# Two-layer diffusion transformer: value chunks of the context first, the last two feed-forward outputs turned by token tile, waits already reached left out, and new orders

## The chip, the cores and the metric

The program runs on the 8 cores of one Trainium2 chip. Each core computes one of the 8 batch elements with its own copy of all weights; nothing passes between cores. The metric is the time in microseconds (us) of one execution on the slowest core. TensorE is called PE, VectorE DVE, ScalarE ACT, GpSimd POOL, and SyncE, which only issues transfers here, SP.

## The reference, cut to what matters

Two transformer layers follow one another. `x` is 224 tokens by 512 for each batch element, the context 750 rows by 512; there are 16 heads of 32. The second layer has biases, a normalised context, gates, and a tanh GELU.

```
def layer(x, cond, ctx):
    xn = adaln(x, cond)                      # p = 0 (layer 0) or 3 (layer 1)
    q, k, v = split(xn @ Wqkv)               # layer 0: rope on q and k
    x = x + softmax(q k^T / sqrt(32)) v @ Wo           # layer 1: times a gate
    q = (norm(x)) @ Wq                       # p = 1 or 4; layer 0: rope
    k, v = ctx @ Wk, ctx @ Wv                # layer 0: rope on k; layer 1: ctx normalised
    x = x + softmax(q k^T / sqrt(32)) v @ Wco
    xn = adaln(x, cond)                      # p = 2 or 5
    h = gelu(xn @ W1 + b1)                   # 2048 wide
    return x + (h @ W2 + b2)                 # layer 1: times a gate
```

## The kernel before, in words

**Stages.** Six stages p = 0 to 5: own attention (0, 3), cross attention (1, 4), feed-forward (2, 5). Beside them the context keys (`fc`, 4 groups of 4 heads, 2 column halves each) and context values (`vc`, 6 tiles of 125 rows) of each layer are projected; they don't depend on `x`, so they can be laid anywhere before the cross attention that reads them. The program starts with those of layer 0.

**Precision by three passes.** Each projection in fp32r is done as high by high, low by high and high by low parts (`three_passes`, lines 65 to 69). So each 128x512 chunk of a weight is loaded by a DMA (256 KB), its high part is made by ACT (`wh`, `cwh`: lines 1095, 1101) and its low part by DVE or POOL (`wl`, `cwl`: lines 834, 839 on DVE, 1242, 1247 on POOL). Likewise each context tile that arrives transposed (250 KB, `cx`) is split by ACT (`cxh`, line 1125) and DVE (`cxl`, line 923).

**What one unit needs.** A unit `fc` multiplies one weight chunk with 374 or 376 context columns, so its first half needs context tiles 0 to 2, its second half tiles 3 to 5: 12 matmuls. A unit `vc` multiplies one context tile with all four value chunks: 12 matmuls of 512 columns. Layer 0's keys then go through rope on DVE (`cm`, `cs`, `cd`, `cfl`: lines 972 to 995), and are stacked by DMA (`kf`, line 609).

**Feed-forward.** `u` (line 67 with x) makes one of 16 slices of 128 hidden columns, `gu` and `ul` (lines 1208, 1210, 1059) GELU and split it, and `dn` adds its part of the output for the two token tiles of 112 rows: 6 matmuls, the three of tile 0 first. The two outputs stay in two PSUM banks through all 16 slices. After the last, DVE adds each tile to the residual (`r`: line 1074, with the gate in line 1072), and in stage 5 SP writes it out.

**What sets the order.** Nothing is scheduled while the program is built. `ORDER` holds a string for each engine, one letter for each event (the letters are in `LETTERS`); the n-th letter of a kind is the n-th event of that kind in `queues()`. Letters that the text uses on PE: `F` key projection of the context, `V` value projection of the context, `x` transposes of `x`, `f` own projection, `k` stacking, `m` score maxima, `s` scores, `a` attention output, `y` output projection, `u` and `D` the feed-forward, and `z`, a matmul of the selector into a free bank whose result nobody reads (line 809). `BANK_TABLE` names the PSUM bank of each PE unit, and `WL_ENGINES`, `CWL_ENGINES`, `XL_ENGINES` which low parts DVE (V) and which POOL (P) makes. Chunks are loaded in the order of `main_stream()` and `ctx_stream()` into 11 and 7 raw slots, each load after the user of the slot's last chunk.

**Waits.** Every event waits for semaphore counts; counts only rise. On PE each unit waits for its operands and, in `claim`, for its bank to be free, whether or not PE has already waited for that count. Where an instruction has more waits than it can hold, instructions that only wait stand ahead of it.

```
def claim(e, i=0):
    for free in bank_free(e, i):
        pe.wait_ge(*free)
    return bank(e, i)
```

## Time and profile before

| what | us |
|---|---|
| median of 3 runs | 424.74 (424.32 to 427.18) |
| profiled execution, whole time | 425.73 |
| its slowest core (3), first to last instruction | 423.9 |
| its other cores | 418.0 to 422.7 |

The profiled execution's whole time is 1.8 us longer than the span of its slowest core; and it is 1.0 us above the median of the runs. Shares and rows are of core 3 unless another is named. A busy matmul in a row is longer than the distance to the next one, since matmuls overlap: what a unit costs PE is read from the distance of starts. "PEclk" is the granted clock as a share of full speed.

### The profile page before, as it was taken

The page shows a single profiled execution, that of the slowest core. Times are in us where ns is not written, and L with a number is a line of the kernel's source. Part 1 is how long each engine was busy: PE and PEld are TensorE (multiplying, and loading weights), DVE is VectorE, ACT ScalarE, POOL GpSimd, SP SyncE. Part 2 cuts the span into 40 slices and gives each one's busy share as a digit, 9 for nine tenths or more (in the row PEclk, how much of TensorE's full clock was granted, in tenths as well). Part 3 has the DMA queues.
Part 4 walks back from the last instruction along what each step waited for, and adds up shares of the span by engine and source line. Part 5 has one row for each costly group of instructions (what it writes and reads, how often), then busy time and mean ns, then how long its engine had stood idle before and what let it go on. Part 6 is the DMA issues. An engine that isn't in the chain of part 4 may idle for free.

```text
span 423.9 us, 9011 instructions; the slowest of 8 cores (418.0 to 423.9 us)
## 1 busy us (share of the span) xinstructions
PE 393.2 (93%) x3169; PEld 321.8 (76%) x3169; DVE 325.4 (77%) x776; ACT 268.9 (63%) x551; POOL 134.4 (32%) x135
## 2 busy tenths in 40 slices
PE   0999999988799999999799999999999999989995
PEld 0977988756567777898778798887887777778893
DVE  3695999989998999774668778897699886546363
ACT  6353785772566888356666299975387667267660
POOL 3112670034201193323213363006163100317560
PEclk9988999999998999999899999999999999999999
DMA  7959677676966800428788955920573600326631
GB/s 204 325 165 199 215 179 162 177 230 149 229 191 152 221 2 2 97 75 202 204 281 265 254 161 144 282 74 2 170 187 115 145 2 2 101 74 196 182 96 43
DMA packets 33211, 65.23 MB, mean 154 GB/s; under 512 B 4272, under 2 KB 5040, under 8 KB 33168
## 3 DMA queue, kind: packets, MB, share of 16 engines
q1 hardware_dynamic: 33168, 64.67, 55.9%
q8 instruction: 26, 0.43, 0.5%
q14 instruction: 17, 0.14, 0.1%
HBM read 56.51 MB, written 3.53 MB: 142 GB/s over the span
## 4 chain that ended last, share of the span: by engine, by line
PE 76%; DVE 11%; DMA 5%; issue 3%; ACT 2%; POOL 1%; SPq 0%; DVEq 0%; ACTq 0%
PE ps L67 16%; PE ps L69 15%; PE ps L68 15%; PE ps L770 7%; PE ps L788 6%; PE ps L744 6%; PE ps L791 5%; DMA sb_raw<-main 4%; DVE sb_shift L1010 2%; PE ps L677 2%; PE ps L759 1%; DVE sb_res L1074 1%; PE ps L748 1%; DMA sb_ctx_raw<-ctxt 1%; POOL sb_rs L1234 1%
## 5 line engine op out<-in xcount | busy, mean ns | idle before, releaser
L1242 POOL TENSOR_TENSOR sb_w_lo_parts<-sb_raw,sb_w_hi_parts 128x512 fp32r<-128x512 f32 x76 | 100.0, 1337 | 213.9 <-ACT sb_w_hi_parts L1095 213.8
L1095 ACT ACTIVATE sb_w_hi_parts<-sb_raw 128x512 fp32r<-128x512 f32 x112 | 66.1, 627 | 21.5 <-DMA sb_raw<-main 17.8
L1186 ACT ACTIVATE sb_pt<-ps 125x448 f32<-125x448 f32 (+1 forms) x128 | 61.5, 548 | 14.1 <-PE ps L770 11.3
L67 PE MATMUL ps<-sb_xh,sb_w_hi_parts 128*128 128x224 f32 x224 | 62.7, 280 | 5.2 <-POOL sb_xl L1265 2.6
L1010 DVE TENSOR_REDUCE sb_shift<-ps 112x1 f32<-112x376 f32 x128 | 61.4, 538 | 5.2 <-PE ps L744 4.9
L69 PE MATMUL ps<-sb_xh,sb_w_lo_parts 128*128 128x224 f32 x224 | 62.0, 277 | 0.0
L68 PE MATMUL ps<-sb_xl,sb_w_hi_parts 128*128 128x224 f32 x224 | 61.9, 276 | 0.0
L67 PEld LDWEIGHTS ps<-sb_xh,sb_w_hi_parts 128*128 128x128 f32 x224 | 43.4, 194 | 8.1 <-issue 4.4
L770 PE MATMUL ps<-sb_qst,sb_kstc 99*125 99x224 f32 (+1 forms) x256 | 42.7, 285 | 1.6 <-ACT sb_qst L1178 1.2
L834 DVE TENSOR_TENSOR sb_w_lo_parts<-sb_raw,sb_w_hi_parts 128x512 fp32r<-128x512 f32 x36 | 28.4, 797 | 20.4 <-ACT sb_w_hi_parts L1095 20.2
L68 PEld LDWEIGHTS ps<-sb_xl,sb_w_hi_parts 128*128 128x128 f32 x224 | 43.5, 194 | 0.7
L69 PEld LDWEIGHTS ps<-sb_xh,sb_w_lo_parts 128*128 128x128 f32 x224 | 43.6, 194 | 0.0
L770 PEld LDWEIGHTS ps<-sb_qst,sb_kstc 99*125 99x125 f32 (+1 forms) x256 | 36.2, 189 | 6.6 <-ACT sb_qst L1178 2.1
L744 PE MATMUL ps<-sb_kstc,sb_qst 96*112 96x376 f32 x128 | 37.2, 363 | 1.1 <-ACT sb_qst L1163 0.5
L791 PE MATMUL ps<-sb_pt,sb_ones 125*32 125x224 f32 (+1 forms) x512 | 36.1, 353 | 0.0
L67 PE MATMUL ps<-sb_ch,sb_cw_hi_parts 128*128 128x374 f32 (+1 forms) x64 | 23.0, 359 | 11.9 <-DVE sb_cl L923 11.5
L1178 ACT ACTIVATE sb_qst<-ps 3x448 fp32r<-3x448 f32 x32 | 16.9, 536 | 18.6 <-PE ps L759 18.1
L744 PEld LDWEIGHTS ps<-sb_kstc,sb_qst 96*112 96x112 f32 x128 | 20.9, 177 | 8.1 <-issue 6.0
L1042 DVE RECIPROCAL sb_rec<-ps 128x224 f32<-128x224 f32 x16 | 24.8, 1549 | 2.6 <-PE ps L791 2.6
L67 PE MATMUL ps<-sb_w_hi_parts,sb_qst 128*112 128x512 f32 x64 | 25.5, 398 | 0.7 <-DVE sb_qst L1059 0.7
L68 PE MATMUL ps<-sb_w_lo_parts,sb_qst 128*112 128x512 f32 x64 | 25.2, 394 | 0.0
L69 PE MATMUL ps<-sb_w_hi_parts,sb_qst 128*112 128x512 f32 x64 | 25.2, 394 | 0.0
(134 smaller groups left out, 874.9 us busy)
## 6 DMA issues: line engine op xcount, KB each, us to landing
sb_raw<-main SPq DMA_DIRECT2D x160, 256.0 KB, 4.8
sb_kstc<-sb_srck SPq DMA_DIRECT2D x48, 93.8 KB, 3.4
sb_kstc<-kflat SPq DMA_DIRECT2D x12, 375.0 KB, 7.4
sb_raw<-ctxw SPq DMA_DIRECT2D x16, 256.0 KB, 7.0
kflat<-sb_srck SPq DMA_DIRECT2D x4, 750.0 KB, 6.2
sb_ctx_raw<-ctx SPq DMA_DIRECT2D x2, 768.0 KB, 10.6
sb_ctx_raw<-ctxt SPq DMA_DIRECT2D x6, 250.0 KB, 6.5
sb_row_bias<-rows SPq DMA_DIRECT2D x4, 256.0 KB, 5.6
```

Source lines behind the costliest of these rows:

```text
L67: pe.matmul(out, a_hi, b_hi, start=first, stop=False)
L68: pe.matmul(out, a_hi, b_lo, start=False, stop=False)
L69: return pe.matmul(out, a_lo, b_hi, start=False, stop=last)
L744: mm = pe.matmul(to[0:TP, 0:HALF], qst[0:STACK, g % 2, j, q * TP:(q + 1) * TP], kstc[0:STACK, g % 3, j, c0:c0 + HALF], start=True, stop=True)
L770: mm = pe.matmul(to[0:kp, k * N:(k + 1) * N], keys[0:STACKM, g % (3 if cross else 2), j, kt * kp:(kt + 1) * kp], qst[0:STACKM, g % 2, j, : ...
L788: pe.matmul(to[HD * j:HD * (j + 1), 0:N], vals[0:kp, kt, HD * h:HD * (h + 1)], probs(p, g, c)[:, j, k, :], start=(kt == 0), stop=(kt == ti ...
L791: mm = pe.matmul(to[HD * j:HD * (j + 1), N:2 * N], ones[0:kp, 0:HD], probs(p, g, c)[:, j, k, :], start=False, stop=(kt == tiles - 1), skip ...
L834: dve.tensor_tensor(lo, raw(i), f32(hi), ALU.subtract).then_inc(s.w_lo_dve, 1)
L1010: dve.tensor_reduce(shift[:, u // 4, u // 2 % 2, to:to + 1], b[0:TP, 0:HALF], AX.X, ALU.max).then_inc(s.max_free, 1)
L1095: act.activation(split_chunk(c)[0], raw(i), ACT.Copy).then_inc(s.w_hi, 1)
L1186: act.activation(probs(p, g, c)[:, j, :, :], bank(("s", p, g, c, j))[0:kp, 0:2 * N].rearrange("p (a n) -> p a n", a=2), ACT.Exp, scale=SCA ...
L1242: pool.tensor_tensor(lo, raw(i), f32(hi), ALU.subtract).then_inc(s.w_lo_pool, 1)
```

## The change

1. `ctx_stream()` loads layer 0's four value chunks first, then its four key chunks; layer 1's value chunks come after its first two key chunks, as before. PE's order begins with the value projection of tile 0 instead of a key projection.
2. `turns()`: in `dn` the last two slices (14 and 15) are no longer done slice by slice but token tile by token tile: tile 0 of both, then tile 1 of both. `y` is not changed by it (its number of last units is 0).
3. `need()`: PE leaves out each wait whose count it has already waited for. The unread pause matmul in layer 0's value projections is left out for tile 0.
4. All five orders, the banks and the division of low parts are new. PE has 47 `z` instead of 35, DVE 36 + 4 = 40 low parts `wl` instead of 36, POOL 72 instead of 76. DVE loses one `xl` to POOL.

```diff
 def ctx_stream():
-    return [c for layer in range(2) for c in
-            [("fc", layer, 0), ("fc", layer, 1)] + [("vc", layer, k) for k in range(KT)] + [("fc", layer, 2), ("fc", layer, 3)]]
+    values = [[("vc", layer, k) for k in range(KT)] for layer in range(2)]
+    keys = [[("fc", layer, g) for g in range(NG)] for layer in range(2)]
+    return values[0] + keys[0] + keys[1][:2] + values[1] + keys[1][2:]
...
     PE="""
-FzzzFFFVVVxVxVffffkkFkkFmmmmVkkkkfmmtfsfftFFssskmmkkktvsvtmmmmsskskkkatmmmtmssattsssssszaayyyyzzzzzzzzzzzxzxzzzfffkkmmmmmmmzzkkmmmmmmmmftmmmmsmmstmmmm
+VFFVVxVxVVzzffzffkkkfmkFmmkFkkmfkFtmmtvmmssFsfktzskfkkFstmsmmvsmkksFkktamssmmtzmatsszsstassyazyzyyzzzzzzzzzzzzxxzzzzzfffzkkmzmmzmmzmmmmmfmmmzmzmzkkmzmm
...
-CWL_ENGINES = "VPPPVVPPPPPPPVVP"
-XL_ENGINES = "PPPVPVVVVVPV"
+CWL_ENGINES = "VVVVPPPPPPPPVPPP"
+XL_ENGINES = "PPPVPVVVPVPV"
...
 def narrow(e):
 
-    return int(e[:2] == ("vc", 0))
+    return int(e[:2] == ("vc", 0) and e[2] > 0)
+
+
+def stage_units(kind):
+
+    return KT if kind == "y" else FC
+
+
+def turns(e):
+
+    n, last = stage_units(e[0]), dict(y=0, dn=2)[e[0]]
+    if e[2] < n - last:
+        return [(e[2], i) for i in range(TT)]
+    j = TT * (e[2] - n + last)
+    return [(k, i) for i in range(TT) for k in range(n - last, n)][j:j + TT]
...
+            reached = {}
+
+            def need(signal, count):
+                if reached.get(signal.name, 0) < count:
+                    pe.wait_ge(signal, count)
+                    reached[signal.name] = count
+
             def claim(e, i=0):
                 for free in bank_free(e, i):
-                    pe.wait_ge(*free)
+                    need(*free)
                 return bank(e, i)
...
-                    _, p, f = e
-                    pe.wait_ge(s.g_lo, at(("ul", p, f)))
-                    pe.wait_ge(*chunk_ready(e))
-                    hi, lo = split_chunk(e)
-                    for i in range(TT):
-                        to = claim(e, i) if f == 0 else bank(("dn", p, 0), i)
+                    _, p, j = e
+                    for f, i in turns(e):
+                        need(s.g_lo, at(("ul", p, f)))
+                        need(*chunk_ready(("dn", p, f)))
+                        hi, lo = split_chunk(("dn", p, f))
+                        to = claim(e, i) if j == 0 else bank(("dn", p, 0), i)
```

PE at the start of the program, before: a unit of the first key chunk on 374 columns (context tiles 0 to 2).

```order
L67 MATMUL ps<-sb_ch,sb_cw_hi_parts 128x374
L68 MATMUL ps<-sb_cl,sb_cw_hi_parts 128x374
L69 MATMUL ps<-sb_ch,sb_cw_lo_parts 128x374
L67 MATMUL ps<-sb_ch,sb_cw_hi_parts 128x374
L68 MATMUL ps<-sb_cl,sb_cw_hi_parts 128x374
```

The same place now: `sb_cw_*` is still the weight chunk, but it is the value weight, and the context tile 0 (`sb_ch`, `sb_cl`) is the other operand. Twelve such rows stand there, and then the key units.

```order
L67 MATMUL ps<-sb_cw_hi_parts,sb_ch 125x512
L68 MATMUL ps<-sb_cw_lo_parts,sb_ch 125x512
L69 MATMUL ps<-sb_cw_hi_parts,sb_cl 125x512
L67 MATMUL ps<-sb_cw_hi_parts,sb_ch 125x512
L68 MATMUL ps<-sb_cw_lo_parts,sb_ch 125x512
```

The first unit needed three context tiles and one chunk; now it needs one tile and, one after the other, four chunks. The two key units stand second and third, and need tiles 0 to 2 and 3 to 5.

DVE at the start, before, after its memsets: L839 is the low part of a context weight chunk, L923 that of a context tile, L972 to L987 rope of the keys, L875 the statistics of `x`.

```order
L839 TENSOR_TENSOR sb_cw_lo_parts<-sb_raw,sb_cw_hi_parts 128x512
L923 TENSOR_TENSOR sb_cl<-sb_ctx_raw,sb_ch 128x4x125 x6
L972 TENSOR_TENSOR sb_gate<-ps,sb_sin 128x374
L974 TENSOR_TENSOR ps<-ps,sb_cos 128x374
L981 STREAM_SHUFFLE sb_fcs<-sb_gate 128x374
L987 TENSOR_TENSOR ps<-ps,sb_fcs 128x374
L972 TENSOR_TENSOR sb_gate<-ps,sb_sin 128x376
```

The same place now (the lines have moved: L952 is the old L923, L868 the old L839, L904 to L910 the old L875 to L881, L876 the old L847, the products with a modulation chunk).

```order
L952 TENSOR_TENSOR sb_cl<-sb_ctx_raw,sb_ch 128x4x125
L868 TENSOR_TENSOR sb_cw_lo_parts<-sb_raw,sb_cw_hi_parts 128x512 x4
L904 BN_STATS sb_st<-sb_res 112x6
L906 BN_AGGR sb_mv<-sb_st 112x2
L910 TENSOR_SCALAR sb_xa<-sb_res,sb_mv,sb_rs 112x512
L952 TENSOR_TENSOR sb_cl<-sb_ctx_raw,sb_ch 128x4x125
L904 BN_STATS sb_st<-sb_res 112x6
L906 BN_AGGR sb_mv<-sb_st 112x2
L952 TENSOR_TENSOR sb_cl<-sb_ctx_raw,sb_ch 128x4x125
L876 ISA sb_raw,sb_mod_raw<-sb_raw,sb_cond_row 128x512
```

Tile 0's low part comes first, the others are spread between the statistics of `x` and the modulation products, and the first rope (L1001 now) stands behind all of those. SP's order agrees: value chunk 0, tile 0, value chunks 1 to 3, a modulation chunk, key chunk 0, `x` (512 KB), tiles 1 and 2, two modulation chunks, `cond`, another one, tiles 3 to 5; cos and sin (375 KB each), which stood between the tiles, are behind the four modulation chunks that follow.

## Rows read from the trace of the kernel before

**Rows 1.** The page's busy times; the waits of PE, longest first.

```profile
PE 393.2 (93%) x3169; PEld 321.8 (76%) x3169; DVE 325.4 (77%) x776; ACT 268.9 (63%) x551; POOL 134.4 (32%) x135
...
PE ps L67 <- DVE sb_cl L923: 11.5, 1, 11.5
```

**Rows 2.** Windows of core 3: PE, PEld, DVE, ACT, POOL busy; PEclk, DMA, GB/s.

```profile
0.00:10.00 10.00, 0.00 (x0) 0.00 (x0) 2.62 (x5) 6.92 (x15) 3.85 (x13) 1.00 0.78 199
10.00:20.00 10.00, 8.47 (x33) 8.37 (x34) 6.18 (x13) 3.56 (x8) 0.88 (x1) 1.00 0.98 321
...
60.00:80.00 20.00, 19.19 (x134) 16.85 (x132) 19.48 (x60) 13.76 (x30) 2.55 (x2) 1.00 0.67 162
80.00:100.00 20.00, 18.61 (x207) 13.28 (x206) 18.46 (x44) 13.77 (x31) 5.63 (x5) 1.00 0.71 197
100.00:120.00 20.00, 15.68 (x91) 11.75 (x90) 18.84 (x51) 7.98 (x16) 4.99 (x8) 1.00 0.94 224
```

**Rows 3.** The first 30 us on ACT: start, us, instruction, [idle before it <- what ended that].

```profile
6.64 0.62 ACT L1125 ACTIVATE sb_ch<-sb_ctx_raw 128x500 fp32r<-128x500 f32 x1 [1.67 <-DMA sb_ctx_raw<-ctxt]
...
12.15 1.24 ACT L1125 ACTIVATE sb_ch<-sb_ctx_raw 128x500 fp32r<-128x500 f32 x2 [1.80 <-DMA sb_ctx_raw<-ctxt]
```

**Rows 4.** The same stretch on DVE.

```profile
7.88 0.69 DVE L839 TENSOR_TENSOR sb_cw_lo_parts<-sb_raw,sb_cw_hi_parts 128x512 fp32r<-128x512 f32 x1 [6.53 <-ACT sb_cw_hi_parts L1101]
8.49 3.52 DVE L923 TENSOR_TENSOR sb_cl<-sb_ctx_raw,sb_ch 128x500 fp32r<-128x500 f32 x4
```

**Rows 5.** PE: the first key unit, the second, the last of four; a value unit.

```profile
11.53 0.65 PE L67 MATMUL ps<-sb_ch,sb_cw_hi_parts 128*128 128x374 f32 x1 [11.53 <-DVE sb_cl L923]
...
17.78 0.33 PE L69 MATMUL ps<-sb_ch,sb_cw_lo_parts 128*128 128x376 f32 x1
...
22.93 0.33 PE L69 MATMUL ps<-sb_ch,sb_cw_lo_parts 128*128 128x376 f32 x1
...
40.00 0.40 PE L67 MATMUL ps<-sb_cw_hi_parts,sb_ch 128*125 128x512 f32 x1
40.23 0.39 PE L68 MATMUL ps<-sb_cw_lo_parts,sb_ch 128*125 128x512 f32 x1
```

**Rows 6.** Groups on DVE: busy us, mean ns, idle before.

```profile
L834 DVE TENSOR_TENSOR sb_w_lo_parts<-sb_raw,sb_w_hi_parts 128x512 fp32r<-128x512 f32 x36 | 28.4, 797 | 20.4 <-ACT sb_w_hi_parts L1095 20.2
L847 DVE CUSTOM_DVE_ANT_0 sb_raw<-sb_raw,sb_cond_row 128x512 f32<-128x512 f32 x24 | 15.6, 681 | 0.0
```

**Rows 7.** Windows in which the granted clock was lower: core 3, then core 4.

```profile
24.00:38.00 14.00, 14.00 (x54) 10.31 (x53) 10.11 (x30) 7.21 (x9) 2.03 (x4) 0.81 0.62 153
...
112.00:118.00 6.00, 5.86 (x19) 4.92 (x20) 5.87 (x15) 3.18 (x5) 0.82 (x1) 0.51 0.64 239
```

**Rows 8.** ACT in layer 0's feed-forward.

```profile
203.63 1.30 ACT L1095 ACTIVATE sb_w_hi_parts<-sb_raw 128x512 fp32r<-128x512 f32 x2 [3.11 <-DMA sb_raw<-main]
...
214.35 1.33 ACT L1095 ACTIVATE sb_w_hi_parts<-sb_raw 128x512 fp32r<-128x512 f32 x2 [2.67 <-DMA sb_raw<-main]
```

**Rows 9.** The chain that ended last: shares by engine, then of 340 to 352 us one piece.

```profile
PE 76%; DVE 11%; DMA 5%; issue 3%; ACT 2%; POOL 1%; SPq 0%; DVEq 0%; ACTq 0%
...
341.44 0.58 PE ps L744 x3
```

**Rows 10.** The idle time of the weight loads for which the profile shows no cause.

```profile
PEld ps L744 <- issue: 6.0, 20, 0.5
```

**Rows 11.** The chain at the end of layer 0's feed-forward, and of the program.

```profile
235.55 1.31 DVE sb_res L1074 x2
...
418.32 0.71 DVE ps L1072
...
419.74 0.62 DVE ps L1072
```

**Rows 12.** The last matmuls of output tiles 0 and 1.

```profile
417.82 0.40 PE L69 MATMUL ps<-sb_w_hi_parts,sb_qst 128*112 128x512 f32 x1
...
418.52 0.40 PE L69 MATMUL ps<-sb_w_hi_parts,sb_qst 128*112 128x512 f32 x1
```

More of the change, by code:

```diff
@@ L118 @@
+tmmsmztsmmmssmsmssmsmmasmmsmsskatmkmmatmsmmssmsssssmmasmsmsmmsmmmkakmmtmtmmmmmasmsmssmsmssmmmmassssttsasssssssaassssXXsaayXXyXXyyFFxzxFuuuuDDuDuuDDuDu
+DFuDuuDDuDuDuuDDDDVVxxFfffkkkfkmfmmkkmkvkmtmtfmmstsvsksfkkksfmstmmmkakkkssFmmmmtgtsattssVsssssaayyyyVVxxVffkfmmkkmkmmmzmmmmFmmmmmfmmtFtsmmsmssmssmmsma
+msmsmsmsmmskkmmammmmmmtmatmsmmssmskmsmmsssmmssssaamtmtmkmmsmssmssmmammsstmmmsssssmmaatssasssssssasssaayyyygzzzzzzzzxzzxzzuuuuDDDuuuDuuuDDDuuDDDuuuDuDD
+DDD
 """,
     DVE="""
-WcccccceEdeElJeWWdEnlJnqdqqqqqqqQxxewEwdfhFfhjFJfjhfJFehjFEmmmmtjtdeTTEmdfhfmfqhFfJFJheEtjjFTmmeqqhqtdFTEJdjjmmmJtmTqqtTmmmmttTToqOqDoQOoDOoDOqDwwrrll
@@ L131 @@
+sstfkkkkssCtwstdswwsttdssssswwwwVwddVwxVxVWfwkfwkkkCfwwfttsssssssCwssssskktwtsssssssskdssssttksswsssstssssssstsssssssssssdddwwxxwwuuwuwwwwuwwwuuwwwuuw
+wwuwwuuuwwwwwwwuuwuu
 """,
     POOL="""
-WWWllxxwwWwwwwwwwwWwwwwwllxwwwWWwwwwwWwWLwwllxwwwwwwwwWllwwwwwwwwwwwwwwwwllWwwwwwwwwwwwllxwwwwwwwwwwwwwww
+WllxxwwwwwWwwwwWWwwwwwwwwwwllxwWwwwwwwWWWwwLwwllxwwwwwwwwWWllwwwwwwwwwwwwwwwllxWwwwwwwwwllxwwwwwwwwwww
 """,
@@ L464, in conds_done, with turn @@
             return [cond_used(by[-1]) for by in (by_act, by_dve) if by]
+        def turn(c, i):
+            for j in range(stage_units(c[0])):
+                if (c[2], i) in turns((c[0], c[1], j)):
+                    return at((c[0], c[1], j), TT, turns((c[0], c[1], j)).index((c[2], i)))
         def chunk_used(c):
@@ L683, in _ @@
                     pause(e, to)
-                    pe.wait_ge(s.ctx_lo, at(("cxl", layer, 3 * i + 2)))
-                    pe.wait_ge(*ctx_chunk_ready(("fc", layer, g)))
+                    need(s.ctx_lo, at(("cxl", layer, 3 * i + 2)))
+                    need(*ctx_chunk_ready(("fc", layer, g)))
                     c0, c1 = KCOLS[i]
@@ L695, in _ @@
                     pause(e, to)
-                    pe.wait_ge(s.ctx_lo, at(("cxl", layer, i)))
+                    need(s.ctx_lo, at(("cxl", layer, i)))
                     c = slice(i * CP, (i + 1) * CP)
@@ L699, in _ @@
                         if i == 0:
-                            pe.wait_ge(*ctx_chunk_ready(("vc", layer, k)))
+                            need(*ctx_chunk_ready(("vc", layer, k)))
                         hi, lo = ctx_chunk(("vc", layer, k))
@@ L715, in _ @@
                 elif kind == "y":
-                    _, p, k = e
-                    pe.wait_ge(s.a_lo, at(("dl", p, k)))
-                    pe.wait_ge(*chunk_ready(e))
-                    hi, lo = split_chunk(e)
-                    for i in range(TT):
-                        to = claim(e, i) if k == 0 else bank(("y", p, 0), i)
+                    _, p, j = e
+                    for k, i in turns(e):
+                        need(s.a_lo, at(("dl", p, k)))
+                        need(*chunk_ready(("y", p, k)))
+                        hi, lo = split_chunk(("y", p, k))
+                        to = claim(e, i) if j == 0 else bank(("y", p, 0), i)
                         c = slice(i * TP, (i + 1) * TP)
@@ L753, in _ @@
                     _, p, g, half = e
-                    pe.wait_ge(s.m_ready, at(("mb", p, g, half)))
+                    need(s.m_ready, at(("mb", p, g, half)))
                     to = claim(e)
@@ L806, in _ @@
                 elif kind == "z":
-                    pe.wait_ge(s.act_const, PICKS)
+                    need(s.act_const, PICKS)
                     pe.matmul(claim(e)[:, 0:2 * 7 * HD], selector[:, 0:P], selector[:], start=True, stop=True)
                 elif kind == "dn":
-                    _, p, f = e
-                    pe.wait_ge(s.g_lo, at(("ul", p, f)))
-                    pe.wait_ge(*chunk_ready(e))
-                    hi, lo = split_chunk(e)
-                    for i in range(TT):
-                        to = claim(e, i) if f == 0 else bank(("dn", p, 0), i)
+                    _, p, j = e
+                    for f, i in turns(e):
[3 more added lines that the diff above has]
+                        to = claim(e, i) if j == 0 else bank(("dn", p, 0), i)
                         c = slice(i * TP, (i + 1) * TP)
```

82 lines of the change are left out of this document (40 added, 42 removed).

## The prediction

> **What bounds the kernel now.** I read the page's busy times first, then the waits of PE, the windows, the start on each engine, and last the chain of waits. PE is busy for 393.2 of 423.9 us [rows 1], so little can be had outside it: 30.7 us stand idle, and 11.5 of them are the one wait before the first matmul, for a low part of the context. The windows show where PE is not alone. From 60 to 100 us DVE is busy for 37.9 of 40 us and PE for 37.8; from 100 to 120 DVE for 18.8 and PE for only 15.7 [rows 2]. There, in own attention and at the head of cross attention, DVE is as much the bound as PE. In the first 20 us it is the transfers: 321 GB/s with a share of 0.98 from 10 to 20 us, while DVE is busy for 8.8 of 20 [rows 2]. In the chain that ended last, PE has 76%, DVE 11%, transfers 5% [rows 9]. So a change of order is worth what it takes from idle PE, and, up to 125 us, what it takes from DVE.
>
> **1. The start.** Before, PE begins at 11.53 [rows 5], after the third context tile's low part. Now it wants tile 0 and one value chunk. Tile 0 was the third transfer, landed at 6.64 [rows 3], and is now the second: one chunk of 256 KB at 321 GB/s is 0.8 us [rows 2], so 5.8. ACT's high part takes 0.62 [rows 3], then DVE makes the tile's and the chunk's low parts, 0.7 each [rows 4]: PE begins at 7.8, which is 3.7 earlier.
>
> That gain isn't kept, by my count. The first unit has 12 matmuls of 512 columns. PE ran key matmuls 0.31 us apart at first (6.25 us from 11.53 to 17.78 for seventeen and three unread ones) and 0.172 apart later, (22.93 - 17.78)/30 [rows 5]. A value matmul is 0.23 [rows 5] at the faster pace and nearly twice that at the slower one, 0.42: the first unit ends at 12.8. Next stands a key unit that wants tiles 1 and 2. By the landing at 12.15, 2137 KB had been ordered before and with it (two chunks, five tiles, cos); now tile 2 ends 2798 KB. At 321 GB/s, 661 KB more are 2.1 us: 14.3. Then ACT 0.6; DVE first has the statistics and the norm of `x`, which it didn't have ahead of the tiles before, then two low parts. I take 17.4 for the key unit, so PE waits 4.5 us. It ends at 19.5. The next wants tile 5, which ends 4572 KB: 19.9, with ACT, DVE and modulation products in DVE's queue 21.9. A second wait, 2.4 us. That unit ends at 24.0. Done by then: one value unit (12 x 0.23 = 2.8 us of work) and two key units (2 x 2.06 = 4.1), 6.9 together. Before, by the same time: four key units (the last row is at 22.93) and 0.7 us of values, 8.9. So PE is 2.0 us behind: **+2.0**. Bounds: -3.7, if nothing waits after the earlier begin, and +5, if tile 5's low part comes after all of the eight modulation products (eight by 0.68 [rows 6], less the two and a bit that I counted ahead of it).
>
> The first row of rope now stands behind the modulation and the transposes of `x`, so DVE may idle more in the first 40 us than it did.
>
> **2. Own attention.** From 40 to 100 us DVE's work counts. Up to the first residual sum DVE loses four low parts of weights (four by 0.80), gains one of a context chunk (0.69) and one modulation product (0.68): 3.2 - 1.4 = 1.8 less [rows 4, 6]. POOL takes them, and it is busy for 8.2 us of 40 there [rows 2]. I take **-1.5**, between 0 (if PE is the later one) and -1.8. The output projection now starts before the last attention unit; but its last slice waits for DVE as before: **-0.5**, between 0 and -1.4, one slice of six value matmuls.
>
> **3. Clock and unread matmuls.** Twelve more `z` are in the order; nine stand between the first own projections and the maxima of cross attention, where there were two, and where PE waits for DVE. If they are all on the path, they cost 12 x 448 columns, some 0.2 us each by the key matmuls' distance, 2.4 us together. But they stand where PE was idle: 4.3 us from 100 to 120 [rows 2], so I count them at nothing. What they may give is clock: in core 4 the granted clock was half of full (1.2 of 2.4 GHz) from 112 to 118 us, right behind that idle stretch, and in core 3 it was 0.81 from 24 to 38 [rows 7]. Six microseconds at half clock are 3 us of PE work; most of it lies beside DVE's maxima. I take **-1.0**, from 0 to -3.0.
>
> The trace shows the clock going down behind a stretch of much idle PE [rows 7]. The Trainium skill ("TensorE: Matmul & The Clock Gate", section "HAM oscillation — how this bites in real kernels") says that a long pause in the matmuls puts the engine back to its slower clock and the next burst begins cold. It speaks against this change: the head start ends in a pause of 4.5 us. By that rule the key unit behind it runs at 0.31 and costs 1.7 us more; by my count it still ends before tile 5 is ready, so the sum would be the same.
>
> **4. Feed-forward of layer 0.** ACT waits 3.11 and 2.67 us for weight chunks at 203 and 214 us [rows 8], and PE behind it. The bytes don't change; one context chunk is loaded ahead of the stage now, a bias row is loaded at its head, and DVE, with time to spare there, makes more of the low parts at 0.8 us. **-1.0**; bounds +1.0 (one 256 KB load more in the way) and -3.1 (the larger wait gone).
>
> **5. The last two slices by token tile.** At the end of the program tile 0 is complete one slice earlier: three value matmuls, 418.52 - 417.82 = 0.7 us [rows 12]. The four DVE steps from 418.32 [rows 11] are in a row: two for tile 0, two for tile 1. With tile 0 done 0.7 earlier the row moves up by 0.7 and tile 1, complete at 418.9, is just in time: **-0.7**. In layer 0 the two sums take 1.31 from 235.55 [rows 11], of which the second starts when tile 1 is ready anyway: 0. What it costs: the weight chunk of slice 14 is freed three matmuls later, with nothing urgent behind it.
>
> **6. Waits left out.** They cost no idle PE that the profile names. The weight loads ahead of the maxima idle for 6.0 us without a cause [rows 10], and "issue" is 3% of the chain [rows 9], 12 us over all engines. Against that, three maxima in a row take 0.58 us [rows 9], 0.193 each, where 376 columns are 0.172: 0.02 by 128 is 2.7 us. I take **-1.5**, between 0 and -6.0.
>
> **Sum.** 2.0 - 1.5 - 0.5 - 1.0 - 1.0 - 0.7 - 1.5 = -4.2. From the profiled execution's 425.7 that is 421.5; it was 1.0 above the median of the runs, so I forecast **420.5** for a median. Its own range, with half of each bound: 417.5 to 423.5.
>
> **The rivals.**
>
> *A. The head start stays.* The tiles land sooner than I reckoned, as fewer bytes are ordered ahead of tile 0, and the two waits (6.9 us) shrink by half. Then the start gives -1.5 instead of +2.0, and the time is **417**. For it: transfers are already at 98% [rows 2], so nothing idles; against it: tile 5 has 4572 KB ahead of and with it, and `x` and four modulation chunks overtook it.
>
> *B. The start is lost and DVE passes it on (slower).* Place: the first 40 us. PE's debt is 5 us at the upper bound of step 1, because DVE makes the modulation before tile 5's low part and the first rope comes only behind the transposes. As DVE is 97% busy from 60 us on (19.48 of 20, rows 2), nothing is made up there; and the clock goes to half behind the pause, 3.0 us. With steps 2 to 4 and 6 at zero and step 5 as above: +5.0 + 3.0 - 0.7 = +7.3, against the median **432**. It decides once the debt is over 5 us with steps 2 to 4 giving nothing. For it: step 1's count itself ends behind. Against it: DVE's work up to there is less, and PE and DVE shared the bound.
>
> *C. It does nothing that can be measured.* The waits weren't on the path (PE was busy there), steps 2 and 4 are limited by the same transfers, and only step 5 and the start are left: 2.0 - 0.7 = +1.3, so **426**.
>
> **How the numbers follow.** Forecast 0.52, A 0.20, B 0.08, C 0.20. About 1% (4.2 us) is what a measurement of this kernel can tell from no change; faster than that is below 420.5. Half of the forecast's case lies there, 0.26, and nearly all of A, 0.19: 0.45. Slower than 429.0: B's 0.08 and 0.01 of C: 0.09. Within: 0.46. The range leaves out B's far half and A's and the forecast's lower ends: 415.5 to 427.0.
>
> **What would show each step.** Step 1: PE's first row near 7.8, then idle before L67 rows for a context low part, about 4.5 and 2.4 us, and the first own projection at about the time it was. Steps 2, 3: DVE under 97% from 60 to 100, PE clock above 0.9 from 105 to 130 in most cores. Step 4: ACT's waits for a main chunk in layer 0's feed-forward under 2 us. Step 5: 0.7 from the last matmul to the end less than before. Step 6: the 6.0 us of issue before L744's weight loads gone, and the cross attention shorter by 1 to 2 us. I am wrong if the first own projection comes 3 us later or earlier than before, or if cross attention changes by over 3 us.

## The result, and the profile after

The changed kernel takes 434.73 us (median of 4 runs, 433.71 to 472.15) beside 425.96 of the kernel before on the same chip; the ratio is 1.021, with a 95% interval of 1.0147 to 1.0275. I had forecast 420.5 and a range up to 427.0: the sign is wrong, and the time lies outside the range. The profiled execution took 434.45 us, 8.7 more than that of before. Where runs below have no ratio, some cores ran at a lower clock throughout; of those only the stretches of the other cores are read.

The page's busy times and PE's waits for the kernel after, core 2, its slowest; they answer to [rows 1].

```profile
PE 396.1 (92%) x3180; PEld 323.2 (75%) x3180; DVE 331.2 (77%) x778; ACT 269.2 (62%) x551; POOL 130.8 (30%) x133
...
PE ps L67 <- DVE sb_w_lo_parts L863: 8.1, 3, 5.2
...
PE ps L67 <- DVE sb_cw_lo_parts L868: 6.6, 2, 6.5
...
PE ps L67 <- DVE sb_cl L952: 5.7, 2, 4.3
...
PE ps L677 <- DVE sb_xa L910: 4.1, 5, 1.7
```

The wait of 11.5 us at the start is gone; in its place stand one of 6.5 and two that add up to 5.7. New are 8.1 us for weight low parts (5.2 in one piece, in layer 0's feed-forward). The wait for the normalised `x` is 4.1 us; before, in core 3, it was 3.1:

```profile
PE ps L648 <- DVE sb_xa L881: 3.1, 5, 0.8
```

Where the time went is read best from the starts of PE's units: the first matmul of a unit at each stage's border, in all eight cores. A unit is written kind, stage, index: `u.2.0` is the first feed-forward slice of stage 2, `a.1.2.0` the attention output of stage 1 for the third group of heads. The table has medians over the cores of the distances, in us (e14 is one of the experiments below; three short stretches that are the same in all three kernels are left out):

| stretch | before | after | e14 |
|---|---|---|---|
| start to first own projection | 40.4 | 42.3 | 39.7 |
| from there to last `y` of own attention 0 | 55.8 | 59.5 | 56.2 |
| to first cross projection | 8.6 | 8.6 | 8.6 |
| cross attention 1, to last `y` | 68.6 | 67.2 | 68.2 |
| feed-forward of layer 0, `u.2.0` to last `dn` | 47.4 | 47.9 | 47.7 |
| to first projection of layer 1 | 10.9 | 12.2 | 10.1 |
| own attention 3 | 47.8 | 46.8 | 46.8 |
| cross attention 4 | 62.7 | 61.5 | 61.5 |
| feed-forward of layer 1, `u.5.0` to last `dn` | 42.3 | 46.8 | 42.4 |

The differences add up to 8.2 us: 5.6 in the first two rows, 4.5 in the last, 1.3 between the layers, 0.5 in layer 0's feed-forward, less 3.7 in the three other attentions. So the loss sits in three places, and my forecast had a loss only in the first row. Layer 0's feed-forward differs most from core to core: 46.1 to 49.7 us before, 45.9 to 53.0 after, and its 53.0 is in core 2, the slowest.

The start on PE in core 3 answers to [rows 5]:

```profile
7.24 0.76 PE L67 MATMUL ps<-sb_cw_hi_parts,sb_ch 128*125 128x512 f32 x1 [7.24 <-DVE sb_cw_lo_parts L868]
...
16.84 0.68 PE L67 MATMUL ps<-sb_ch,sb_cw_hi_parts 128*128 128x374 f32 x1 [4.84 <-DVE sb_cl L952]
17.31 0.52 PE L68 MATMUL ps<-sb_cl,sb_cw_hi_parts 128*128 128x374 f32 x1
...
20.12 0.51 PE L68 MATMUL ps<-sb_cl,sb_cw_hi_parts 128*128 128x374 f32 x1
20.43 0.51 PE L69 MATMUL ps<-sb_ch,sb_cw_lo_parts 128*128 128x374 f32 x1
22.22 0.44 PE L67 MATMUL ps<-sb_ch,sb_cw_hi_parts 128*128 128x376 f32 x1 [1.27 <-DVE sb_cl L952]
```

PE begins at 7.24 (I said 7.8), waits 4.84 us (4.5), and its third unit begins at 22.22 (21.9). Its second wait is 1.27 us, not 2.4, since the key unit behind the pause has its matmuls 0.31 us apart and ends later than I had it; the third unit has them 0.17 apart. Windows of core 3, to be read beside [rows 2]:

```profile
10.00:20.00 10.00, 5.16 (x17) 4.38 (x16) 6.29 (x16) 6.05 (x8) 3.09 (x5) 0.71 0.98 314
60.00:80.00 20.00, 18.86 (x128) 16.47 (x128) 18.77 (x54) 16.38 (x30) 5.01 (x4) 1.00 0.51 142
80.00:100.00 20.00, 19.35 (x212) 13.88 (x211) 19.80 (x50) 16.28 (x32) 8.26 (x7) 1.00 0.65 181
100.00:120.00 20.00, 17.37 (x102) 13.55 (x101) 19.15 (x53) 5.34 (x13) 6.40 (x9) 1.00 0.91 247
```

From 60 to 100 us DVE is busy for 38.6 of 40 us, more than the 37.9 of before, where I had forecast less. PE works 17.4 instead of 15.7 us from 100 to 120.

The pause in layer 1's feed-forward, core 2; all cores have it, 2.85 us long. `ul.5.8` is DVE's split of slice 8 in stage 5. ACT, DVE and PE:

```profile
397.88 0.42 ACT L1239 ACTIVATE ps<-ps,sb_cols 128x224 f32<-128x224 f32 x1
400.94 1.15 ACT L1124 ACTIVATE sb_w_hi_parts<-sb_raw 128x512 fp32r<-128x512 f32 x2 [2.64 <-PE ps L69]
402.33 0.63 ACT L1124 ACTIVATE sb_w_hi_parts<-sb_raw 128x512 fp32r<-128x512 f32 x1 [0.23 <-PE ps L69]
402.86 0.43 ACT L1237 ACTIVATE sb_qst<-ps,sb_cols 128x224 fp32r<-128x224 f32 x1
...
403.78 0.39 DVE L1088 TENSOR_TENSOR sb_qst<-ps,sb_qst 128x224 fp32r<-128x224 f32 x1 [3.93 <-ACT ps L1239]
404.09 2.36 DVE L863 TENSOR_TENSOR sb_w_lo_parts<-sb_raw,sb_w_hi_parts 128x512 fp32r<-128x512 f32 x2
...
401.83 0.40 PE L69 MATMUL ps<-sb_w_hi_parts,sb_qst 128*112 128x512 f32 x1
404.92 0.74 PE L67 MATMUL ps<-sb_w_hi_parts,sb_qst 128*112 128x512 f32 x1 [2.69 <-DVE sb_w_lo_parts L863]
```

Read it from below: PE waits for a low part that DVE makes at 404.09. DVE was idle for 3.93 us before it, since `ul.5.8` (L1088) stands ahead in its queue and waits for ACT's GELU; and on ACT three splits (L1124) stand ahead of that GELU, which wait for PE to give back a high slot. PE waits for itself, through two queues. Its clock is granted at 0.5 for 3.4 us behind the pause, here and in five other cores, whose stage takes 46.7 to 46.9 us; in cores 3 and 4 the clock stays at full and the stage takes 45.2 or 45.3.

Between the layers, core 3: DVE's normalisation of the second tile of `x`, and POOL's low parts.

```profile
240.07 0.55 DVE L910 TENSOR_SCALAR sb_xa<-sb_res,sb_mv,sb_rs 112x512 f32<-112x512 f32 x1
...
240.99 3.76 POOL L1271 TENSOR_TENSOR sb_w_lo_parts<-sb_raw,sb_w_hi_parts 128x512 fp32r<-128x512 f32 x3
241.06 3.98 DVE L910 TENSOR_SCALAR sb_xa<-sb_res,sb_mv,sb_rs 112x512 f32<-112x512 f32 x1 [0.44 <-POOL sb_rs L1263]
```

The same instruction takes 0.55 us and, begun 0.07 us after the first of three POOL instructions in a row, 3.98; both end within 0.3 us of each other. Before there were two of them:

```profile
239.54 2.53 POOL L1242 TENSOR_TENSOR sb_w_lo_parts<-sb_raw,sb_w_hi_parts 128x512 fp32r<-128x512 f32 x2
239.60 2.75 DVE L881 TENSOR_SCALAR sb_xa<-sb_res,sb_mv,sb_rs 112x512 f32<-112x512 f32 x1 [0.44 <-POOL sb_rs L1234]
```

And in core 5 alone, in cross attention 1 of the kernel after, a product of 4 columns (0.16 us at the median):

```profile
155.54 3.79 POOL L1276 TENSOR_TENSOR sb_cw_lo_parts<-sb_raw,sb_cw_hi_parts 128x512 fp32r<-128x512 f32 x3
159.27 2.52 POOL L1271 TENSOR_TENSOR sb_w_lo_parts<-sb_raw,sb_w_hi_parts 128x512 fp32r<-128x512 f32 x2
...
157.90 3.91 DVE L885 SCALAR_TENSOR_TENSOR sb_mod<-sb_mod_raw,sb_cols 128x4 f32<-128x4 f32 x1
```

It ends with POOL's run. PE then waits 2.45 us, and the stretch to the last `y` takes 26.1 us from `a.1.2.0` on, where the other seven cores need 21.9.

### The profile page after: what moved, and what is told of

Same layout as the page of the kernel before. It is cut to its first block, busy times and chain, and to the rows that moved or that the text cites. A ratio compares the mean times of both kernels' runs of the same rounds, so it can differ in the third digit from the quotient of the medians.

```text
span 432.7 us, 8699 instructions; the slowest of 8 cores (424.0 to 432.7 us)
## 1 busy us (share of the span) xinstructions
PE 396.1 (92%) x3180; PEld 323.2 (75%) x3180; DVE 331.2 (77%) x778; ACT 269.2 (62%) x551; POOL 130.8 (30%) x133
## 4 chain that ended last, share of the span: by engine, by line
PE 58%; DVE 20%; DMA 7%; issue 6%; ACT 6%; POOL 2%; SPq 1%; DVEq 0%; ACTq 0%
PE ps L67 12%; PE ps L68 11%; PE ps L69 11%; PE ps L817 5%; PE ps L799 5%; PE ps L820 5%; DVE sb_shift L1039 4%; DMA sb_raw<-main 4%; PE ps L773 4%; DMA sb_cond_row<-cond 2%; DVE sb_raw L876 1%; DVE sb_rec L1071 1%; DVE sb_xa L910 1%; ACT sb_w_hi_parts L1124 1%; PE ps L706 1%
## 5 line engine op out<-in xcount | busy, mean ns | idle before, releaser
L1271 POOL TENSOR_TENSOR sb_w_lo_parts<-sb_raw,sb_w_hi_parts 128x512 fp32r<-128x512 f32 x72 | 94.7, 1329 | 219.9 <-ACT sb_w_hi_parts L1124 219.6
L1124 ACT ACTIVATE sb_w_hi_parts<-sb_raw 128x512 fp32r<-128x512 f32 x112 | 66.9, 628 | 24.4 <-DMA sb_raw<-main 12.8
L1215 ACT ACTIVATE sb_pt<-ps 125x448 f32<-125x448 f32 (+1 forms) x128 | 61.5, 549 | 11.5 <-PE ps L799 6.0
L799 PE MATMUL ps<-sb_qst,sb_kstc 99*125 99x224 f32 (+1 forms) x256 | 42.4, 282 | 0.9 <-ACT sb_qst L1207 0.4
L863 DVE TENSOR_TENSOR sb_w_lo_parts<-sb_raw,sb_w_hi_parts 128x512 fp32r<-128x512 f32 x40 | 32.0, 820 | 9.6 <-ACT sb_w_hi_parts L1124 9.5
L773 PE MATMUL ps<-sb_kstc,sb_qst 96*112 96x376 f32 x128 | 36.3, 354 | 0.2 <-ACT sb_qst L1192 0.2
L1088 DVE TENSOR_TENSOR sb_qst<-ps,sb_qst 128x224 fp32r<-128x224 f32 x32 | 12.2, 387 | 31.5 <-ACT ps L1239 31.3
L1145 ACT ACTIVATE sb_xh<-sb_xm 128x224 fp32r<-128x224 f32 x24 | 9.3, 390 | 40.5 <-DVE sb_xm L939 40.1
L67 PE MATMUL ps<-sb_w_hi_parts,sb_qst 128*112 128x512 f32 x64 | 26.3, 410 | 2.7 <-DVE sb_w_lo_parts L863 2.7
L67 PE MATMUL ps<-sb_cw_hi_parts,sb_ch 128*125 128x512 f32 x48 | 20.9, 435 | 6.6 <-DVE sb_cw_lo_parts L868 6.6
L68 PE MATMUL ps<-sb_w_lo_parts,sb_qst 128*112 128x512 f32 x64 | 26.2, 409 | 0.0
L69 PE MATMUL ps<-sb_w_hi_parts,sb_qst 128*112 128x512 f32 x64 | 26.2, 409 | 0.0
```

What stands on the lines that cost most here:

```text
L67: pe.matmul(out, a_hi, b_hi, start=first, stop=False)
L68: pe.matmul(out, a_hi, b_lo, start=False, stop=False)
L69: return pe.matmul(out, a_lo, b_hi, start=False, stop=last)
L773: mm = pe.matmul(to[0:TP, 0:HALF], qst[0:STACK, g % 2, j, q * TP:(q + 1) * TP], kstc[0:STACK, g % 3, j, c0:c0 + HALF], start=True, stop=True)
L799: mm = pe.matmul(to[0:kp, k * N:(k + 1) * N], keys[0:STACKM, g % (3 if cross else 2), j, kt * kp:(kt + 1) * kp], qst[0:STACKM, g % 2, j, : ...
L863: dve.tensor_tensor(lo, raw(i), f32(hi), ALU.subtract).then_inc(s.w_lo_dve, 1)
```

## The experiments

Each edit is told against the kernel named; a ratio is to the kernel before, with its 95% interval. Queues are written as the events in their order: `wl` is a low part, `wh` a high part, `ul` and `gu` the split and the GELU of a feed-forward slice, `mx` a maximum, `mf` the end of a modulation, `cln` statistics of the context, `to` and `se` ACT's part of the shifts and the exponentials.

**e1: waits alone.** The kernel before with `need()` on PE.

```diff
-                    pe.wait_ge(*free)
+                    need(*free)
```

> The kernel before with all its orders, only PE's reached waits left out. My forecast gave this -1.5 us (0 to -6.0), spread over the attention stages: whole time 0.996 of the kernel before. Rival (waits cost nothing, because PE's sequencer runs ahead of the matmuls): within 0.3 us, 1.000. A second rival, that leaving them out costs time: slower by 1 us or more.

Measured: 0.998 (0.9955 to 1.0006). Of PE's 477 instructions that only wait, 146 are left in core 3. The idle time of the maxima's weight loads that had no cause [rows 10] goes from 6.0 to 2.1 us in core 3:

```profile
PEld ps L771 <- issue: 2.1, 6, 0.4
```

But the pure stretch of maxima and scores, `a.1.1.0` to `a.1.2.0`, falls only from 13.9 to 13.7 us. The waits did idle the loads; there they were hardly on the path. The interval holds my -1.5 us (0.9965) and also no change at all; the likeliest value is about half of mine.

**e2: token tiles alone.**

```diff
-    n, last = stage_units(e[0]), dict(y=0, dn=0)[e[0]]
+    n, last = stage_units(e[0]), dict(y=0, dn=2)[e[0]]
```

> The kernel before with all its orders and waits, only the last two feed-forward slices turned by token tile. My forecast: -0.7 us (0.9984), all of it between the last matmul and the end: the last four DVE steps start 0.7 us earlier. Rival: the end doesn't move, since tile 1's last matmul stands where it stood and the end waits for it: 0.

Measured: 0.9996 (0.9975 to 1.0018), so no ratio can see it; the trace can. In core 3 the last matmul starts at 416.33 and the last residual sum at 417.51 (and takes 0.69); before, at 418.52 and 420.38:

```profile
415.44 0.70 DVE L1097 TENSOR_TENSOR ps<-ps,sb_gate 112x512 f32<-112x512 f32 x1 [2.93 <-PE ps L69]
...
416.33 0.39 PE L69 MATMUL ps<-sb_w_hi_parts,sb_qst 128*112 128x512 f32 x1
...
417.51 0.69 DVE L1099 TENSOR_TENSOR sb_res<-sb_res,ps 112x512 f32<-112x512 f32 x1
```

And before:

```profile
420.38 0.69 DVE L1074 TENSOR_TENSOR sb_res<-sb_res,ps 112x512 f32<-112x512 f32 x1
```

From the last matmul to the start of the last sum: 1.18 instead of 1.86 us, 0.68 less in this core. I had said 0.7.

**e3: layer 1's feed-forward put back.** The changed kernel up to the last sum of cross attention 4, then the order, banks and low parts of before.

> The changed kernel up to the last residual sum of layer 1's cross attention; from there on every engine has the order, banks and division of low parts of the kernel before (waits left out and the tile turn stay). Theory: layer 1's feed-forward lost its time by its new order, where ACT's GELU of slice 9 stands behind splits of chunks that haven't landed; then the stage from u.5.0 to the last dn takes 42.5 us instead of 46.9 and the whole time falls by 3 to 4.5 us from the changed kernel, to about 1.012 of the kernel before. Rival: the stage is longer because the state it inherits is worse (clock, transfers behind); then it stays at 46 to 47 us and the whole time at 1.02.

Measured: 1.014 (1.010 to 1.018), and the stage 42.3 us in every core instead of 46.8. It was the order, not what the stage inherits. By the ratios the whole time fell by 0.7%, 3.0 us.

**e4: layer 0's feed-forward put back.**

> The changed kernel, with only layer 0's feed-forward (from the residual sum of cross attention to the sum behind the feed-forward) in the order, banks and division of low parts of the kernel before. Theory: that stage's loss is its new order, ACT's GELUs behind splits for chunks in flight; it falls from 50 to 53 us to about 46 to 49, whole time 3 to 4 us less than the changed kernel, about 1.012. Rival: the stage is bound by the transfers, which come later as cross attention now ends with fewer chunks loaded ahead; then the stage keeps its 50 to 53 us and the time 1.02.

Measured: 1.0228 (1.0185 to 1.0271). The two parts of the stage, up to `dn.2.8` and from there, are again near those of before (27.6 and 19.7 us; before 28.0 and 19.4, after 31.6 and 15.8), but the whole is 47.4 where before has 47.4 and after 47.9, and the time doesn't fall. My theory falls: the 50 to 53 us stood in three cores of one execution. With the changed order the median core needs 47.9 (after), 46.3 (e3) and 46.9 us (e13), with that of before 47.4, 48.0 (e1) and 47.9 (e16): no order is ahead by more than the executions differ. ACT waits for its chunks in both, 3.11 us in core 3 before [rows 8] and 4.61 in core 2 after. That these transfers set the time of the stage is argued, not tested.

**e5: two low parts moved, in the changed kernel.** DVE's order:

```diff
-ul.5.6 ul.5.7 ul.5.8 wl:dn.5.6 wl:dn.5.7 ul.5.9
+ul.5.6 ul.5.7 wl:dn.5.6 wl:dn.5.7 ul.5.8 ul.5.9
```

> The changed kernel with one edit in DVE's order: the low parts of the chunks of dn.5.6 and dn.5.7 stand ahead of ul.5.8 instead of behind it. Theory: the 2.85 us pause of PE ahead of dn.5.6 (in all cores) comes from DVE's queue: that low part waits behind ul.5.8, that for ACT's GELU 8, and that stands behind three splits that wait for high slots. With the edit dn.5.6 starts 1.4 us after dn.5.5 as its neighbours do, the clock doesn't fall to half there, and the stage from u.5.0 to the last dn falls from 46.8 to 42.5 us: whole time 4 us less than the changed kernel (about 1.012). Rival: ACT's queue is late anyway and the pause only moves to the next units (u.5.10, dn.5.7): the stage falls by under 1 us.

No ratio. In cores 0, 1, 6 and 7 (granted 0.979 to 0.990 of full speed over the whole run) the stage took 42.3 or 42.4 us. Core 0: ACT's splits still wait 2.63 us, and PE no longer notices.

```profile
391.29 1.28 DVE L863 TENSOR_TENSOR sb_w_lo_parts<-sb_raw,sb_w_hi_parts 128x512 fp32r<-128x512 f32 x2
...
392.46 1.16 ACT L1124 ACTIVATE sb_w_hi_parts<-sb_raw 128x512 fp32r<-128x512 f32 x2 [2.63 <-PE ps L69]
...
392.89 0.40 PE L67 MATMUL ps<-sb_w_hi_parts,sb_qst 128*112 128x512 f32 x1
393.58 0.39 PE L67 MATMUL ps<-sb_w_hi_parts,sb_qst 128*112 128x512 f32 x1
```

4.5 us of 46.8: the pause of 2.85 and what the half clock cost behind it, 1.6, as the two cores without it show. The rival (the wait only moves on) is out.

**e6: unread matmuls in the first pause.** 20 `z` between `vc.0.0` and `fc.0.0.0`.

> The changed kernel with 20 unread matmuls of the selector (448 columns) between the first value unit and the key unit, in the pause of 4.2 to 5.7 us. The rule weighed in the prediction (a cold key unit costs 1.7 us and the sum stays the same): the granted clock stays at full, the key unit ends 1.7 us earlier, vc.0.1 starts at about 24.5 us in all cores instead of 24.5 to 26.5, and the first own projection at about 41.6 in all cores instead of 41.6 to 44.1: whole time 1 to 2 us less. Rival (as I forecast): the third unit waits for tile 5 in any case and the first own projection stays where it is: 0. Or: the unread matmuls themselves delay the key unit by up to 2 us.

No ratio. The key unit ran at full clock (matmuls 0.18 us apart), but the third unit began at 21.5 to 22.1 us, only 0.6 earlier at the median than without the edit, and the clock then fell behind the second pause in six of eight cores. The first own projection stood at 42.8 us (41.1 to 43.2), no earlier than 42.3. So the clock of the key unit costs nothing by then, as the prediction had it; the 1 to 2 us that I now expected did not come.

**e7: the changed start in front of the order of before.**

> The kernel before with the start of the changed one: context stream, and on every engine the changed order up to the transposes of x and their split, then the order of before for all that is left (two copies of layer 0's last values moved ahead on ACT), with waits left out and the tile turn. It has the changed start and the own attention of before. Theory: the start alone costs 3.2 us (1.9 at the first own projection, and two key units less against one value unit more done by then, 4.1 - 2.8 = 1.3), so that the time is about 1.007 and the first matmul of own attention's output product comes 3 us later than before. Rival: the start costs only the 1.9 us, and the 3.7 us between the first own projection and the last y come from the new order of own attention: 1.004.

The first own projection came at 57 us. The sixth context chunk (the second key chunk) needs a high slot that all six value units of the changed start hold, and its split stood on ACT ahead of everything that follows: in core 1 ACT waits 5.20 us for PE before it. The splice made a stall of its own and says nothing on the price of the start. It suggests why the changed order puts two key units off.

**e8: POOL held.** After the second reciprocal root of stage 3 POOL waits for both tiles to be normalised.

```diff
+                    if e == ("rs", 3, 1):
+                        pool.wait_ge(s.xn_ready, at(("nrm", 3, 1)))
```

> The changed kernel; POOL, after the second reciprocal root of stage 3, waits until DVE has normalised both tiles of x (L910) before it makes further low parts. Theory: DVE's normalisation takes 3.97 us there, against 0.55 elsewhere, since three low parts on POOL run through it (3.76 us; before two, 2.53, and DVE 2.75), and PE waits 1.9 to 2.6 us for it. With POOL held, L910 takes 0.55 us, the pause ahead of x.3.1 goes, and the stretch from the last dn to the first own projection of layer 1 falls from 12.2 to about 10.3 us: whole time 1.5 to 2 us less. Rival: the long L910 is something else (a wait that isn't shown), and stays at 3.97.

No ratio; the stretch between the layers falls from 12.2 to 10.2 us, and L910 takes 0.55 us in all cores. Core 2:

```profile
238.25 0.55 DVE L910 TENSOR_SCALAR sb_xa<-sb_res,sb_mv,sb_rs 112x512 f32<-112x512 f32 x1 [0.44 <-POOL sb_rs L1263]
...
238.87 3.78 POOL L1271 TENSOR_TENSOR sb_w_lo_parts<-sb_raw,sb_w_hi_parts 128x512 fp32r<-128x512 f32 x3 [0.66 <-DVE sb_xa L910]
```

**e9: e5 and e8 together.**

> The changed kernel with both small repairs at once: the two low parts ahead of ul.5.8 on DVE, and POOL held until both tiles are normalised in stage 3. Theory (4.6 us for the first, by 46.9 - 42.3 for the stage, and 2.0 for the second, by 12.2 - 10.2): 6.6 us less than the changed kernel, ratio to the kernel before 1.021 - 0.0155 = 1.006. Rival (what is gained in one stage is lost in the next, since the transfers set the pace): 1.015 or more.

Measured: 1.0086 (1.0004 to 1.0168). Against the changed kernel that is 1.25% of 425, 5.3 us of 6.6 expected, by intervals that are both wide. The stretch between the layers was as in e8 (10.1), and layer 1's feed-forward 42.4 us in five cores as in e5; in cores 2 and 3, with the clock granted at 0.81, it took 48, and in core 6, with 3.4 us at half, 44.0. Two cores of the eight (1 and 5) still had the 3.9 us of L885.

**e10: stage 0 of before in the changed kernel.**

> The changed kernel with everything up to the residual sum of own attention 0 in the order of before (context stream, five orders, banks, division of low parts). Theory: start and own attention of the changed order cost 5.6 us together (by first matmuls: 1.9 up to the first own projection, 3.7 from there to the last y), and nothing later depends on them: 5.6 us less than the changed kernel, ratio 1.008. Rival (my forecast's: own attention gained 2.0 and the start lost 2.0): the ratio stays at 1.021.

No ratio, and another bad seam: a table load on ACT, a context split and a modulation product now stood ahead of the transposes of `x`, which came 2 us late. Open until e14.

**e11: POOL held in the kernel before.**

> The kernel before with POOL held until both tiles of x are normalised in stage 3. There two low parts on POOL run through the normalisation (2.53 us, DVE 2.75) and PE waits 0.7 us ahead of x.3.1. Theory: DVE 0.55 us, the wait goes, 0.7 us less (0.998), in the trace 10.9 to 10.2 us from the last dn to the first own projection. Rival: the held low parts come later and layer 1's first projection waits for them: 0 or slower by up to 1 us.

No ratio; the stretch is 10.1 instead of 10.9 us, in all cores.

**e12: the gaining parts of both, with e10's seam.**

> What gained in either kernel: stage 0 and both feed-forwards in the order of before, both cross attentions and own attention 3 in the changed order, waits left out, tile turn, POOL held in stage 3. Theory, by the stretches: cross attention 1 -1.2, the hold -0.7, own attention 3 -0.9, cross attention 4 -1.3, waits and tile turn -0.5 together: 4.6 us less than the kernel before, 0.989. Rival (stretches measured in another order don't add up: what one loads ahead the next lacks): 0.997 to 1.003.

Measured: 1.0277 (1.0136 to 1.0417), where I expected 0.989. The seam cost about 2 us as in e10, the clock was granted at half behind it, and the product L885 (L884 in this kernel) took 3.9 us in three cores.

**e13: e9 and the modulation step moved.** DVE's order:

```diff
-mx.1.3.13 mf.2 mx.1.3.14
+mx.1.3.13 mx.1.3.14
...
-cln.2 cln.3
+cln.2 mf.2 cln.3
```

> e9 (both repairs) with one more edit in DVE's order: the modulation step mf.2 (L885, L886) stands six events later, where POOL is idle, instead of beside a run of five low parts on POOL. Theory: at 156 us either L885 (3.9 us) or L886 (1.3 us) runs into the POOL run, by chance and core; where it is L885, the core loses 4.1 us in the stretch from a.1.2.0 to the last y (26.0 instead of 21.9), and the slowest core sets the time. With the edit all cores have 21.9, L885 and L886 take under 0.2, and the time falls by 2 to 4 us from e9: ratio 1.000 to 1.004. Rival: the slowest core is set by layer 0's feed-forward (transfers) and the time stays at 1.009.

Measured: 1.0033 (0.9998 to 1.0067). The stretch from `a.1.2.0` is 21.2 us in all cores, also 0.7 less than the 21.9 that the undisturbed cores of e9 had, and L885 takes under 0.2. Whether this one edit is worth anything in the time isn't shown, as the interval overlaps that of e9. But together three moved events of DVE and one wait of POOL have taken back 1.8 of the 2.1%.

**e14: e13 with stage 0 of before, the seam mended.**

> e13 with everything up to the residual sum of own attention 0 in the order of before (context stream, orders, banks, low parts), and at the seam the silu, one context split and load and two modulation products where before has them. Theory: stage 0 of the changed kernel costs 5.6 us and nothing later depends on it: 5.6 us less than e13, ratio 0.987 to 0.991. Rival (the work that the changed start leaves undone is made up for later): the same as e13.

Measured: 0.994 (0.991 to 0.9969); from e13 that is 0.9%, 3.9 us, not 5.6. The first two stretches are 5.9 us shorter, but cross attention 1 gives 1.8 back (68.2 against 66.4 in e13). In four cores its clock is granted at half for 3.4 to 6.8 us, which doesn't happen in e13, and they need 68.7 to 69.8; the four others need 67.6 to 67.7, so that 1.3 us of the 1.8 has another cause, which is open. And the slowest core profits less than the median: from `a.0.0.0` to the last `y` its cores need 15.9 to 20.0 us, those of the changed order 17.2, all eight. In the two cores that need most (6 and 2) ACT waits for a transfer, 2.88 and 2.39 us; core 6:

```profile
85.33 0.63 ACT L1122 ACTIVATE sb_w_hi_parts<-sb_raw 128x512 fp32r<-128x512 f32 x1 [2.88 <-DMA sb_raw<-main]
```

**e15: e14 with both feed-forwards of before.**

> e14 with both feed-forwards in the order of before as well: of the changed orders only cross attention 1, own attention 3 and cross attention 4 are left. Both feed-forward orders take the same time once the pause in layer 1 is gone (47.4 against 47.3 us in layer 0, 42.4 against 42.3 in layer 1), so it equals e14 within 0.3%: 0.987 to 0.991. Rival: the feed-forward of before was tuned together with its own cross attention and is slower behind another: 1 to 3 us more than e14.

Measured: 0.9955 (0.9928 to 0.9982): no difference from e14 that can be told.

**e16: the kernel before, waits left out, token tiles, POOL held.**

> The kernel before with all its orders; waits left out, tile turn, and POOL held in stage 3. Theory: -0.7 for the hold (as e11's trace has it: 10.9 to 10.1 us), about -0.5 to -0.9 for the waits by e1's ratio, 0 for the tile turn: 0.996 to 0.998. Rival: all within the noise, 1.000.

Measured: 0.9955 (0.993 to 0.9981). So these three small edits to the kernel before give as much as e14, which has them too, and beside them the new orders of the five other stages with their repairs. Of those orders no gain can be told in the whole time.

**e17, e18: the waiting split moved behind the exponentials,** in e14 and e16. ACT's order:

```diff
-wh:y.0.0 to.0.2.0 to.0.2.1 se.0.2.0.0 se.0.2.0.1 to.0.3.0 to.0.3.1
+to.0.2.0 to.0.2.1 se.0.2.0.0 se.0.2.0.1 to.0.3.0 to.0.3.1 wh:y.0.0
```

> e14 with one edit in ACT's order: the split of the first output weight of own attention 0 stands six events later, behind to.0.3.1. Theory: the stretch from a.0.0.0 to the last y is 15.6 to 16 us in all cores (16.6 at the median and up to 20.1 in e14), the slowest core loses 1 to 3 us less: ratio 0.987 to 0.992. Rival: PE needs that chunk at the head of the output projection, and the wait moves there: 0.994 as e14.

> e16 with the same edit. Theory: 0.5 to 2 us less than e16, ratio 0.990 to 0.994, all cores at 15.6 to 16 us in the stretch. Rival: the same as e16, 0.9955.

e17 has no ratio, e18 1.0018 (0.993 to 1.0107), which decides nothing. The cores agree: 18.0 us in fourteen of the sixteen, whose clock was granted at 0.90 to 0.93 over the run, and 16.4 in the two others (0.99). That is 0.7 above the 15.7 of the best cores in e16 and 0.1 above its median, so the 15.6 to 16 that I expected did not come. Two cores are too few to say that the wait made the spread; whether the time gains stays open too.

## Why the prediction was wrong

- **Step 1, the start (+2.0).** Right by its own measure: 42.3 against 40.4. But what I asked of the trace was too little. By the first own projection the changed order has done two key units less and one value unit more, 4.1 - 2.8 = 1.3 us of PE. The debt is 3.2, and my list of what would show me wrong only looked at the clock on the wall. Up to there DVE, too, has done less: it is busy for 21.0 instead of 25.9 us in core 3.
- **The weighed rule.** In core 3 the clock is granted at half from within the pause on, until 21.1 us, and the key unit's matmuls are 0.31 us apart. That agrees with the rule of the Trainium skill ("TensorE: Matmul & The Clock Gate", section "HAM oscillation — how this bites in real kernels"), by which the burst behind a long pause begins cold. By e6 it did not matter for the sum, as I had said.
- **Step 2, own attention (-2.0 with the output products): the first step that failed.** Measured +3.7. I counted DVE's low parts and products and forgot the rope of the two key units put off. Up to the first own projection DVE does four ropes before and two after; then four to five before and six after, at 0.54 + 0.56 + 0.58 + 0.55 = 2.2 us each. Core 3, that stretch (columns as in [rows 2]), before and after:

```profile
42.10:98.80 56.70, 54.29 (x458) 45.54 (x458) 53.68 (x150) 41.60 (x90) 20.26 (x16) 1.00 0.69 186
```

```profile
41.80:101.30 59.50, 57.09 (x473) 47.88 (x473) 55.83 (x154) 47.01 (x94) 24.48 (x20) 1.00 0.60 163
```

The four rope steps take 13.3 instead of 10.0 us there, and the low parts of the keys 0.5 more, against 1.4 less of weight low parts. DVE's busy time rises by 2.15 us, with the stretch 2.8 longer. PE has 2.8 us more as well: 1.3 of units put off, and five more `z` (six instead of one; the first line of PE's new order, as printed above, has one `z` too many). That the loss of these two stretches is that of stage 0's order is shown: with the order of before (e14) they are 5.9 us shorter than in e13. That it is the work put off, rope above all, is argued from these rows; how it divides between rope, units and `z` wasn't tried.

- **Step 3, clock (-1.0).** The size is about right. Before, seven cores have their clock at half for 3.4 to 6.8 us between 110 and 134 us, after none between 100 and 130, and cross attention 1 is 1.5 us shorter at the median. But the one core of before that kept its clock needs 68.0 us there, after 67.2, so by this one core about 0.6 of the 1.5 is the clock, and the rest is a gain of the order that I had not counted. My sign for DVE, under 97% from 60 to 100 us, was no sign: before it was 37.9 of 40, 95%, and 97% only up to 80. What I did not see is L885 beside POOL, +4.1 us or more in one to three cores.
- **Step 4, feed-forward of layer 0 (-1.0).** +0.5, within what the executions differ (e4). ACT still waits up to 4.61 us in core 2, not under 2.
- **Step 5, token tiles (-0.7).** Right, 0.68 in one core's trace (e2). But the step spoke of the last two slices alone, and for the rest of layer 1's feed-forward the sum had no term, so zero. It cost +4.5, the largest miss after step 2. I had the two orders before me and did not ask of each low part what stands ahead of it in DVE's queue.
- **Step 6, waits (-1.5).** About half of it, if anything (e1).
- **Not in the sum:** the normalisation between the layers, +1.3; own attention 3, -1.0; cross attention 4, -1.2.
- **Rival B** (432) had the sign and nearly the time, by another mechanism, so by luck: a debt of 5 us and a half clock in the first 40 us, all else zero. The debt was 3.2, and 4.5 + 1.3 us came from places that it did not name.

## What to carry to other kernels

When an order moves a unit across a border, count all its work on every engine (here the rope of a key, 2.2 us of DVE) and compare what is done by then, not only the time. For each value that a bound engine waits for, walk up its maker's queue and ask what the instruction ahead waits for: `ul` ahead of a low part whose chunk was ready cost 4.5 us. With eight cores the slowest sets the time, so look at each core: a stall like that of L885 (4.1 us or more in one to three cores) doesn't show in a median.
